# A preactivation convolution on one core: ScalarE seeds the residual into PSUM and evicts every tile, VectorE keeps the stencil, TensorE sums the pixels in four column strips

## The chip, the cores and the metric

One core of a Trainium2 chip runs the whole kernel. The metric is the device time of one execution in microseconds; three executions of the kernel before took 1667.69, 1667.95 and 1669.01 us, median 1667.95.

## The reference

For each of 16 images of 192 channels, 128 x 128 pixels, float32:

```python
g = _gn(x)                     # 32 groups of 6 channels, eps 1e-5
edges = conv(g, laplacian)     # per channel: 4*centre - up - down - left - right, zero padding
y = conv1x1(g + edges, merge_w) + merge_b[None, :, None, None]
x = x + y
```

Since the group's mean is subtracted before the zero padding, a pixel outside the image counts as the mean of x. The kernels work on raw x: the stencil is 5*centre minus the four neighbours, the division by the deviation is put into the weights (192 x 192), and the mean goes into a bias per output channel.

## The kernel before, in words

An image lies on 128 partitions as three streams: stream 0 is channels 0 to 127 in the upper 64 rows, stream 1 the same channels in the lower 64 rows, stream 2 channels 128 to 191, whose upper half of the image is on partitions 0 to 63 and whose lower half is on 64 to 127. A ring of six slots in SBUF holds 16 rows of each stream (a step `k`, four to an image); SP loads a slot anew once both stores out of it have landed. Work goes in eight subtiles `s` to an image, each of 8 rows of each stream, 3 x 1024 elements for a partition.

For subtile s+1, VectorE adds each pixel's upper and left-hand neighbours to a padded buffer `q` (`neighbours_inside`, L468), adds two shifted views of `q` into `z` (`neighbour_sum`, L481) and forms 5x minus that sum in `z` (`stencil`, L490), each in an instruction over two streams and one over the third. GpSimd fills the outer columns of `q` (`neighbours_edges`), ScalarE carries its last row to its first (`carry`, L375), and the next subtile waits for both. `z` has two buffers, `q` one.

For subtile s, TensorE multiplies `z` with the scaled weights in two halves `h` of 512 columns (`mix_to_a`, `mix_to_b`). A half has full 128 x 128 products, a pair on 64 rows each (L594, L595) and a pair of 64 columns each (L609, L610), and for stream 2 a product of x itself with the identity (L608), which adds the residual. VectorE evicts streams 0 and 1, adding bias and residual, in one instruction of 2048 elements (L500), into the ring; TensorE's next subtile waits for that (`m1_evacuated`). ScalarE evicts stream 2 (L383). SP stores from the ring.

The statistics of image n+1 are taken during image n: ScalarE sums each 2048 elements and their squares into `partials` (L328, 24 instructions to an image). After subtile 6 VectorE adds these up (`sum_partials`), TensorE averages them over the groups (`group_averages`), and ScalarE, GpSimd and VectorE make mean, deviation and scaled weights in turn (`mean_pads_and_std`, `variance`, `reciprocal_std`, `scale_weights_to_a`). For image 0 VectorE sums the pixels while the loads land.

Each engine goes through its own list in the order written. Images 1 to 14 are a loop on every engine, with ring places from registers; images 0 and 15 are written out.

Of the kernel before, what the change touches and what calls it, by code (L numbers as in the profile page):

```python
# [15 lines left out]
GROUPS = 32  # L16
# [5 lines left out]

# [8 lines left out]
ROWS = SLOT_ROWS + 2  # L31
# [10 lines left out]
QW = W + 1  # L42

# [3 lines left out]

# [3 lines left out]
PREP = 6  # L51


def conv_preact_kernel(nc: bass.Bass, x, w_lhst, bias_cols, group_avg, identity, out):
    x_flat = x.rearrange("b c h w -> b c (h w)")
    out_flat = out.rearrange("b c h w -> b c (h w)")
# [3 lines left out]
    with ExitStack() as ctx:  # L60
# [6 lines left out]
        def sem(name):  # L67
# [3 lines left out]
        q = sb("q", [P, STREAMS, SUB_ROWS + 1, QW])  # L71
        z = sb("z", [P, 2, STREAMS, SUB])

        unused = sb("unused", [P, SLOT_ROWS * W], U8)
        w_raw = sb("w_raw", [P, WTS])
        wts = sb("wts", [P, WTS])
        gavg = sb("gavg", [P, GAVG])
        ident = sb("ident", [P, P])

        pairs = sb("pairs", [P, 13, 2])  # L80
        (mean_square, square_mean, var, var_floor, var_eps, std, rstd0, rstd_sq, newton, newton_scaled, newton_factor,
         rstd, mean_rstd) = (pairs[:, n, :] for n in range(13))
        bias_raw = sb("bias_raw", [P, 2])
        bias = sb("bias", [P, 2])
        partials = sb("partials", [P, 2, STREAMS, STEPS])
        sums = sb("sums", [P, 2, 2])
        mean = sb("mean", [P, STREAMS])
        constants = sb("constants", [P, 3, 2])
        eps, minus_half, three_halves = (constants[:, n, :] for n in range(3))
# [8 lines left out]
        constants_ready = sem("constants_ready")  # L98
        loaded = [sem(f"loaded{k}") for k in range(STEPS)]
        first_loaded = [sem(f"first_loaded{t}") for t in range(2)]  # L100
        stored = sem("stored")
        partial_ready = sem("partial_ready")
        sums_ready = sem("sums_ready")
# [3 lines left out]
        prep_step = sem("prep_step")  # L107
        var_ready = sem("var_ready")
        var_floor_ready = sem("var_floor_ready")
        std_ready = sem("std_ready")  # L110
        rstd0_ready = sem("rstd0_ready")
        rstd_ready = sem("rstd_ready")
        mean_rstd_ready = sem("mean_rstd_ready")
        first_sums_ready = sem("first_sums_ready")
        q_inside_a_ready = sem("q_inside_a_ready")
        q_inside_b_ready = sem("q_inside_b_ready")
# [3 lines left out]
        weights_to_a_ready = sem("weights_to_a_ready")  # L120
        weights_to_b_ready = sem("weights_to_b_ready")
        bias_sums_ready = sem("bias_sums_ready")
        bias_ready = sem("bias_ready")
        q_edges_ready = sem("q_edges_ready")
        s_ready = sem("s_ready")
        s_a_ready = sem("s_a_ready")
        z_ready = sem("z_ready")
        m1_ready = sem("m1_ready")
        m2_ready = [sem(f"m2_ready{h}") for h in range(2)]
        m1_evacuated = sem("m1_evacuated")  # L130
        m2_evacuated = [sem(f"m2_evacuated{h}") for h in range(2)]


        def load_count(k):
            return 16 * (4 if k in (0, STEPS - 1) else 3)

        def landed(img, k):


            return load_count(k) * (img + 1) - (32 if k == STEPS - 1 else 0)  # L140

        STATS = 2 * STREAMS * STEPS

        CARRIES = SUBS - 1

        def slot(img, k, turn=0):

            base = ((img * STEPS + (k + turn)) % RING) * SLOT
            return ring[:, bass.ds(base, SLOT)].rearrange("p (t r c) -> p t r c", t=STREAMS, r=ROWS)

        def rows(img, s, first, count):

            r = 1 + (s * SUB_ROWS) % SLOT_ROWS + first
            return slot(img, s * SUB_ROWS // SLOT_ROWS)[:, :, r:r + count, :]

        def wait_past(engine, semaphore, count):

            if not isinstance(count, int) or count > 0:
                engine.wait_ge(semaphore, count)
# [3 lines left out]

        @block.sync
        def _(sp):
            def load(img, k):

                dst = slot(img, k)
                r0 = k * SLOT_ROWS - 1
                bot0 = 0 if k == 0 else 1  # L170
                bot1 = ROWS - 1 if k == STEPS - 1 else ROWS
                if 0 < k < STEPS - 1:
                    sp.dma_start(dst[:, 0:2, 1:ROWS, :].rearrange("p t r c -> p t (r c)"),
                                 x_half[img, 0:CA, :, (r0 + 1) * W:(r0 + ROWS) * W]).then_inc(loaded[k], 16)
                else:
                    own = isinstance(img, int) and img == 0 and k == STEPS - 1
                    top_loaded, bottom_loaded = first_loaded if own else (loaded[k], loaded[k])
                    sp.dma_start(dst[:, 0, 1:ROWS, :].rearrange("p r c -> p (r c)"),
                                 x_flat[img, 0:CA, (r0 + 1) * W:(r0 + ROWS) * W]).then_inc(top_loaded, 16)
                    sp.dma_start(dst[:, 1, bot0:bot1, :].rearrange("p r c -> p (r c)"),  # L180
                                 x_flat[img, 0:CA, (HALF + r0 + bot0) * W:(HALF + r0 + bot1) * W]
                                 ).then_inc(bottom_loaded, 16)
                sp.dma_start(dst[0:CB, 2, 1:ROWS, :].rearrange("p r c -> p (r c)"),
                             x_flat[img, CA:C, (r0 + 1) * W:(r0 + ROWS) * W]).then_inc(loaded[k], 16)
                sp.dma_start(dst[CB:P, 2, bot0:bot1, :].rearrange("p r c -> p (r c)"),
                             x_flat[img, CA:C, (HALF + r0 + bot0) * W:(HALF + r0 + bot1) * W]
                             ).then_inc(loaded[k], 16)

            def store(img, s, k=None):

                sp.wait_ge(m1_evacuated, img * SUBS + s + 1)
                src = rows(img, s, 0, SUB_ROWS)
                a, b = s * SUB, (s + 1) * SUB
                sp.dma_start(out_half[img, 0:CA, :, a:b],
                             src[:, 0:2, :, :].rearrange("p t r c -> p t (r c)")).then_inc(stored, 16)
                if k is not None:


                    before = k + RING - STEPS
                    sp.wait_ge(loaded[before % STEPS], landed(img + before // STEPS, before % STEPS))  # L200
                sp.wait_ge(m2_evacuated[1], img * SUBS + s + 1)
                sp.dma_start(out_half[img, CA:C, 0, a:b],
                             src[0:CB, 2, :, :].rearrange("p r c -> p (r c)")).then_inc(stored, 16)
                sp.dma_start(out_half[img, CA:C, 1, a:b],
                             src[CB:P, 2, :, :].rearrange("p r c -> p (r c)")).then_inc(stored, 16)

            def image(img, loads):
                for k in range(STEPS):
                    subs = SUBS // STEPS
                    for s in range(k * subs, (k + 1) * subs):  # L210
                        store(img, s, k if k in loads and s % subs == 0 else None)
                    if k in loads:

                        sp.wait_ge(stored, 48 * (img * SUBS + (k + 1) * subs))
                        ahead = k + RING
                        load(img + ahead // STEPS, ahead % STEPS)

            for t in range(RING):
                if t >= STEPS:

                    sp.wait_ge(loaded[t % STEPS], landed(0, t % STEPS))
                load(t // STEPS, t % STEPS)
                if t == 0:
                    sp.dma_start(w_raw[:, :], w_lhst).then_inc(consts_loaded, 16)
                    sp.dma_start(gavg[:, :], group_avg).then_inc(consts_loaded, 16)
                    sp.dma_start(ident[:, :], identity).then_inc(consts_loaded, 16)
                    sp.dma_start(bias_raw[:, :], bias_cols).then_inc(consts_loaded, 16)
            image(0, range(STEPS))
            with sp.Fori(1, B - 2) as img:
                image(img, range(STEPS))  # L230
            image(B - 2, range(RING - STEPS))
            image(B - 1, ())

            sp.wait_ge(stored, 48 * B * SUBS)


        @block.gpsimd
        def _(pool):
            def variance(img):
                pool.wait_ge(mean_square_ready, img + 1)  # L240
                pool.tensor_tensor(square_mean, mean[:, 1:3], mean[:, 1:3], ALU.mult).then_inc(prep_step, 1)
                pool.wait_ge(prep_step, img * PREP + 1)
                pool.tensor_tensor(var, mean_square, square_mean, ALU.subtract).then_inc(var_ready, 1)

            def reciprocal_std(img):

                pool.wait_ge(rstd0_ready, img + 1)
                pool.tensor_tensor(var_eps, var_floor, eps, ALU.add).then_inc(prep_step, 1)  # L250
# [425 lines left out]
```

## Time and profile before

| | |
|---|---|
| time, median of three runs | 1667.95 us |
| profiled execution, first to last instruction (span) | 1665.4 us |
| mean granted TensorE clock | 0.994 |
| VectorE busy | 1600.0 us, 96% |
| TensorE busy | 1556.7 us, 93% |
| ScalarE busy | 1001.4 us, 60% |
| GpSimd busy | 387.4 us, 23% |
| DMA, 415.93 MB | 74.5% of 16 engines' span, 250 GB/s |

The profiled execution has no time of its own beside its span: the runs' times lie 2.3 to 3.6 us above it, which is what lies ahead of the first and behind the last instruction. Busy shares are means over 16 images and a head and tail. Ends of matmuls are modelled, so distances between starts are the better measure of TensorE.

### The profile page before, as it was taken

What the parts mean: (1) busy time and instruction counts of PE and PEld (TensorE: products, weight loads), DVE (VectorE), ACT (ScalarE), POOL (GpSimd) and SP (SyncE); (2) the same over time, 40 slices, a digit from 0 to 9 for tenths busy, and PEclk for the clock granted to TensorE, in tenths of its full rate; (3) what the DMA queues carried; (4) which work ended last, traced back from release to release, by engine and by line L of the source; (5) the groups of instructions that cost most, each with busy time, mean ns of one, the idle gap of its engine ahead of it and who ended that gap; (6) DMA issues with size and microseconds to landing.
All of it is one profiled execution on the core that took longest, in us unless ns stands there. A gap on an engine that the chain in (4) does not pass through costs nothing.

```text
span 1665.4 us, 16993 instructions
## 1 busy us (share of the span) xinstructions
PE 1556.7 (93%) x4448; PEld 508.2 (31%) x4448; DVE 1600.0 (96%) x966; ACT 1001.4 (60%) x1322; POOL 387.4 (23%) x423
## 2 busy tenths in 40 slices
PE   0499999999999999999999999999999999999998
PEld 0133323333333333333333333333333333333322
DVE  5799999999999999999999999999999999999996
ACT  4476674748657476674747657475674648667311
POOL 0303114232221312114231221322114230231320
PEclk9999999999999999999999999999999999999999
DMA  9667778878777777868868777777878868777334
GB/s 315 206 222 259 265 241 274 273 236 274 260 250 273 261 256 255 272 238 274 274 236 275 258 253 272 258 261 252 269 243 273 273 238 275 255 262 267 127 114 151
DMA packets 84046, 415.93 MB, mean 250 GB/s; under 512 B 9920, under 2 KB 10304, under 8 KB 59456
## 3 DMA queue, kind: packets, MB, share of 16 engines
q1 hardware_dynamic: 84032, 415.77, 74.5%
q8 instruction: 6, 0.10, 0.0%
q14 instruction: 8, 0.07, 0.0%
HBM read 214.40 MB, written 201.33 MB: 250 GB/s over the span
## 4 chain that ended last, share of the span: by engine, by line
PE 40%; DVE 31%; issue 19%; ACT 5%; DMA 2%; DVEq 1%; SPq 1%; POOL 1%; ACTq 0%; POOLq 0%
DVE z L481 10%; DVE q L468 7%; PE m L607 7%; DVE ring L500 7%; PE m L609 7%; PE m L592 6%; PE m L594 6%; DVE z L490 6%; PE m L608 6%; PE m L593 5%; ACT unused L328 3%; DMA ring<-x_dram 2%; ACT q L375 1%; DVEq L468 1%; PE small L578 0%
## 5 line engine op out<-in xcount | busy, mean ns | idle before, releaser
L328 ACT ACTIVATE unused<-ring 128x2048 uint8 (+1 forms) x372 | 708.6, 1905 | 67.5 <-DMA ring<-x_dram 46.5
L481 DVE TENSOR_TENSOR z<-q 128x2048 f32<-128x2048 f32 (+1 forms) x256 | 437.5, 1749 | 27.3 <-POOL q L285 27.0
L490 DVE SCALAR_TENSOR_TENSOR z<-ring,z 128x2048 f32<-128x2048 f32 (+1 forms) x256 | 437.2, 1747 | 0.0
L468 DVE TENSOR_TENSOR q<-ring 128x2032 f32 (+3 forms) x256 | 433.9, 1735 | 0.0
L284 POOL TENSOR_TENSOR q<-ring,mean 128x24 f32<-128x24 f32 (+1 forms) x128 | 192.4, 1503 | 950.2 <-ACT q L375 945.3
L383 ACT ACTIVATE ring<-m,bias 128x512 f32 (+1 forms) x256 | 173.9, 683 | 252.5 <-PE m L610 252.1
L592 PE MATMUL m<-z,wts 128*128 128x512 f32 x512 | 287.3, 643 | 22.9 <-DVE ring L500 22.5
L500 DVE SCALAR_TENSOR_TENSOR ring<-m,bias,ring 128x2048 f32 (+1 forms) x128 | 299.7, 2341 | 8.9 <-PE m L595 8.9
L607 PE MATMUL m<-z,wts 128*128 128x512 f32 x512 | 290.0, 648 | 0.0
L594 PE MATMUL m<-z,wts 64*128 64x512 f32 x512 | 287.6, 641 | 0.0
L595 PE MATMUL m<-z,wts 64*128 64x512 f32 x512 | 287.5, 641 | 0.0
L609 PE MATMUL m<-z,wts 128*64 128x512 f32 x512 | 276.7, 622 | 0.0
L610 PE MATMUL m<-z,wts 128*64 128x512 f32 x512 | 276.7, 622 | 0.0
L608 PE MATMUL m<-ring,ident 128*128 (+1 forms) x512 | 265.7, 601 | 0.0
L593 PE MATMUL m<-z,wts 128*128 128x512 f32 x512 | 262.3, 594 | 0.0
L592 PEld LDWEIGHTS m<-z,wts 128*128 128x128 f32 x512 | 76.3, 188 | 215.4 <-issue 215.2
L375 ACT ACTIVATE q<-q 128x387 f32<-128x387 f32 x112 | 58.2, 520 | 133.6 <-DVE z L481 133.6
L608 PEld LDWEIGHTS m<-ring,ident 128*128 128x128 f32 x512 | 98.2, 192 | 123.8 <-issue 123.8
L593 PEld LDWEIGHTS m<-z,wts 128*128 128x128 f32 x512 | 97.6, 191 | 123.0 <-issue 123.0
L594 PEld LDWEIGHTS m<-z,wts 64*128 64x128 f32 x512 | 75.6, 185 | 194.9 <-issue 194.9
L607 PEld LDWEIGHTS m<-z,wts 128*128 128x128 f32 x512 | 76.2, 188 | 189.0 <-issue 188.7
L283 POOL TENSOR_TENSOR q<-ring 128x381 f32 (+1 forms) x16 | 59.5, 3719 | 267.9 <-ACT ring L344 201.9
(63 smaller groups left out, 590.2 us busy)
## 6 DMA issues: line engine op xcount, KB each, us to landing
out_dram<-ring SPq DMA_DIRECT2D x128, 1024.0 KB, 4.6
ring<-x_dram SPq DMA_DIRECT2D x32, 2176.0 KB, 8.6
out_dram<-ring SPq DMA_DIRECT2D x256, 256.0 KB, 4.8
ring<-x_dram SPq DMA_DIRECT2D x96, 544.0 KB, 10.3
ring<-x_dram SPq DMA_DIRECT2D x32, 1088.0 KB, 5.0
ring<-x_dram SPq DMA_DIRECT2D x16, 1152.0 KB, 7.8
ring<-x_dram SPq DMA_DIRECT2D x16, 1024.0 KB, 7.4
ring<-x_dram SPq DMA_DIRECT2D x16, 576.0 KB, 11.5
```

The lines of the kernel that those rows point to most:

```text
L328: act.activation(unused[:, :], slot(img, k, RING * kind)[:, t, 1:1 + SLOT_ROWS, :].rearrange("p r c -> p (r c)"), ACT.Square if kind else ...
L468: dve.tensor_tensor(q[:, t, 1:SUB_ROWS + 1, 1:W], x9[:, t, 0:SUB_ROWS, 1:W], x9[:, t, 1:SUB_ROWS + 1, 0:W - 1], ALU.add).then_inc(ready, 1)
L481: dve.tensor_tensor(zs[:, t, :, :], q[:, t, 0:SUB_ROWS, 0:W], q[:, t, 1:SUB_ROWS + 1, 1:QW], ALU.add).then_inc(ready, 1)
L490: op = dve.scalar_tensor_tensor(out=zs, in0=here[:, t, :], scalar=5.0, in1=zs, op0=ALU.mult, op1=ALU.subtract)
L500: dve.scalar_tensor_tensor(out=dst, in0=m1[:, :, :, :].rearrange("p t h c -> p t (h c)"), scalar=bias[:, 0:1], in1=dst, op0=ALU.add, op1=A ...
L592: pe.matmul(m1[:, 0, h, :], w_aa, zt[:, 0, :], start=True, stop=False)
L593: pe.matmul(m1[:, 1, h, :], w_aa, zt[:, 1, :], start=True, stop=False)
L594: pe.matmul(m1[:, 0, h, :], w_ba[0:CB, :], zt[0:CB, 2, :], start=False, stop=True)
L595: mm = pe.matmul(m1[:, 1, h, :], w_ba[CB:P, :], zt[CB:P, 2, :], start=False, stop=True)
L607: pe.matmul(m2[:, h, :], w_bb, zt[:, 2, :], start=True, stop=False)
L608: pe.matmul(m2[:, h, :], ident[:, :], xt, start=False, stop=False)
L609: pe.matmul(m2[0:CB, h, :], w_ab, zt[:, 0, :], start=False, stop=True)
```

## The change

ScalarE copies x of all three streams into the PSUM tile (`seed`), TensorE adds its products to what lies there (no product starts afresh, none multiplies by the identity), and ScalarE evicts all of it with the bias (`evacuate`). Each half `h` of 3 x 512 columns has one PSUM buffer, and ScalarE's order is: evict half 0, carry, seed half 0 of the next subtile, squares, evict half 1, seed half 1. TensorE sums the pixels of each 16-row step of the next image with 0/1 matrices of 32 columns, one for each of four runs of 4 rows, each into its own 32 partitions of one PSUM bank (48 products to an image). ScalarE only squares, in 8 instructions to an image (4096 or 2048 elements). VectorE does the stencil and the chain of the deviation, which GpSimd did; GpSimd keeps the outer columns, in one instruction. Weights and bias have two buffers; the upper pad row has a tile of its own, and two small loads to an image; the stores of a subtile wait for its second half. No loops are left in the program.

```diff
-        m1 = pb("m1", [P, 2, 2, TILE])
-        m2 = pb("m2", [P, 2, TILE])
+        m = pb("m", [P, 2, STREAMS, TILE])
+        pixel_sums = pb("pixel_sums", [P, TILE])
...
         def _(act):
+            def squares(n, k, part):
+                act.wait_ge(loaded[k], landed(n, k))
...
+                wait_past(act, partial_ready, number)
...
+                act.activation(unused[:, 0:size].rearrange("p (t f) -> p t f", t=2 - part), planes, ACT.Square,
+                               accum_out=partials[:, part, k:k + 1]).then_inc(partial_ready, 1)
...
+            def seed(n, s, h):
...
+                wait_past(act, evacuated[h], n * SUBS + s)
+                act.activation(m[:, h, :, :], tile_rows(n, s, h), ACT.Identity).then_inc(seeded[h], 1)
+            def evacuate(n, s, h):
+                act.wait_ge(summed[h], n * SUBS + s + 1)
...
+                act.activation(here[:, 0:2, :], m[:, h, 0:2, :], ACT.Identity, bias=bias[:, n % 2, 0:1])
+                act.activation(here[:, 2, :], m[:, h, 2, :], ACT.Identity,
+                               bias=bias[:, n % 2, 1:2]).then_inc(evacuated[h], 1)
+            squared_at = ((0,), (1,), (2,), (3,), (), (4,), (5, 6, 7), ())
...
+                    if more and s == SUBS - 1:
+                        means_and_pads(n + 1)
+                        bottom_pads(n + 1)
+                        deviation(n + 1)
+                    evacuate(n, s, 0)
+                    if following[0] < B:
+                        if following[1] < SUBS - 1:
+                            carry(*following)
+                        seed(*following, 0)
+                    if more:
+                        next_squares(n, s)
+                        if s == SUBS - 1:
+                            scale_weights(n + 1)
+                    evacuate(n, s, 1)
+                    if following[0] < B:
+                        seed(*following, 1)
         def _(dve):
...
+                        if s == SUBS - 2 and n + 1 < B:
+                            sum_runs(n + 1)
+                            sum_squares(n + 1)
+                    elif n + 1 < B:
+                        neighbours(n + 1, 0)
+                        variance(n + 1)
+                        top_neighbours(n + 1)
+                        neighbour_sum(n + 1, 0)
+                        reciprocal_deviation(n + 1)
+                        stencil(n + 1, 0)
         def _(pe):
+            def set_bits():      # six products into m, once, ahead of everything
...
+            def sum_pixels(n, k):
...
+                for t in range(STREAMS):
+                    of = gof[:, 0:GROUPS] if t < 2 else gof[:, GROUPS:GSUM]
+                    for run in range(RUNS):
...
+                        mm = pe.matmul(pixel_sums[run * GROUPS:(run + 1) * GROUPS, :], of, tile,
+                                       start=k == 0 and t == 0, stop=k == STEPS - 1 and t == STREAMS - 1,
+                                       tile_position=(0, run * GROUPS), skip_group_check=True)
...
+            pixels_at = ((0,), (1,), (), (), (), (2,), (3,), ())
...
+                    pe.wait_ge(z_ready, g + 1)
+                    pe.wait_ge(seeded[0], g + 1)
+                    whole(n, g, 0)
+                    half_rows(n, g, 0)
+                    half_columns(n, g, 0).then_inc(summed[0], 1)
+                    pe.wait_ge(seeded[1], g + 1)
+                    half_columns(n, g, 1)
+                    half_rows(n, g, 1)
+                    whole(n, g, 1).then_inc(summed[1], 1)
+                    if n + 1 < B:
+                        for k in pixels_at[s]:
+                            sum_pixels(n + 1, k)
+                        if s == SUBS - 2:
+                            group_averages(n + 1)
```

`whole` is three 128 x 128 products, `half_rows` and `half_columns` a pair each; `group_averages` waits for the sums of pixels, makes two products, waits for the sums of squares and makes the six of before.

## Rows read from the trace of the kernel before

**Rows 1.** The page: busy us (share of the span) and instructions; shares of the chain.
```profile
PE 1556.7 (93%) x4448; PEld 508.2 (31%) x4448; DVE 1600.0 (96%) x966; ACT 1001.4 (60%) x1322; POOL 387.4 (23%) x423
...
PE 40%; DVE 31%; issue 19%; ACT 5%; DMA 2%; DVEq 1%; SPq 1%; POOL 1%; ACTq 0%; POOLq 0%
```
**Rows 2.** Timeline of VectorE, one subtile (start us, us, instruction).
```profile
801.28 3.39 DVE L468 TENSOR_TENSOR q<-ring 128x2032 f32 x2
804.59 3.42 DVE L481 TENSOR_TENSOR z<-q 128x2048 f32<-128x2048 f32 x2
807.92 3.42 DVE L490 SCALAR_TENSOR_TENSOR z<-ring,z 128x2048 f32<-128x2048 f32 x2
811.26 2.35 DVE L500 SCALAR_TENSOR_TENSOR ring<-m,bias,ring 128x2048 f32 x1
813.52 2.27 DVE L468 TENSOR_TENSOR q<-ring 128x2032 f32 x1
```
**Rows 3.** Timeline of TensorE in the same subtile.
```profile
801.51 1.10 PE L592 MATMUL m<-z,wts 128*128 128x512 f32 x2 [0.41 <-DVE ring L500]
...
806.37 0.69 PE L594 MATMUL m<-z,wts 64*128 64x512 f32 x1
...
807.42 1.12 PE L607 MATMUL m<-z,wts 128*128 128x512 f32 x2
...
809.34 0.64 PE L609 MATMUL m<-z,wts 128*64 128x512 f32 x1
809.35 0.64 PE L610 MATMUL m<-z,wts 128*64 128x512 f32 x1
...
810.35 1.13 PE L607 MATMUL m<-z,wts 128*128 128x512 f32 x2
```
**Rows 4.** Groups by line and shape, ScalarE and VectorE (count | busy us, mean ns).
```profile
L328 ACT ACTIVATE unused<-ring 128x2048 uint8 x336 | 640.0, 1905 | 58.2 <-DMA ring<-x_dram 38.3 <-ACT unused L328 7.9
...
L383 ACT ACTIVATE ring<-m,bias 128x512 f32 x224 | 152.1, 683 | 184.5 <-PE m L610 184.1
...
L375 ACT ACTIVATE q<-q 128x387 f32<-128x387 f32 x112 | 58.2, 520 | 133.6 <-DVE z L481 133.6
...
L526 DVE TENSOR_REDUCE partials<-ring 128x1 f32<-128x2048 f32 x3 | 6.7, 2276 | 0.0
```
**Rows 5.** Timeline of ScalarE, one eviction and what follows it.
```profile
810.56 0.69 ACT L383 ACTIVATE ring<-m,bias 128x512 f32 x1 [1.99 <-PE m L610]
811.14 1.90 ACT L328 ACTIVATE unused<-ring 128x2048 uint8 x1
```
**Rows 6.** Timeline of TensorE around the group averages of one image.
```profile
848.28 0.22 PE L566 MATMUL small<-sums,gavg 128*64 128x2 f32 x1 [1.13 <-DVE sums L434]
...
849.14 1.12 PE L607 MATMUL m<-z,wts 128*128 128x512 f32 x2
```
**Rows 7.** Stretch behind it: length, busy us of PE, PEld, DVE, ACT, POOL, granted clock.
```profile
849.00:854.00 5.00, 5.00 (x13) 1.41 (x14) 4.80 (x3) 0.98 (x5) 3.23 (x1) 0.66 1.00 418
```
**Rows 8.** Timeline of TensorE: start of image 0 and of image 15.
```profile
67.85 2.07 PE L592 MATMUL m<-z,wts 128*128 128x512 f32 x2
...
1562.27 0.38 PE L578 MATMUL small<-pairs,w_raw 128*128 128x1 f32 x2
...
1563.41 1.12 PE L592 MATMUL m<-z,wts 128*128 128x512 f32 x2
```
**Rows 9.** Timeline: VectorE's last sum of image 0; ScalarE's last eviction and SP's last store.
```profile
49.73 0.15 DVE L434 TENSOR_REDUCE sums<-partials 128x2 f32<-128x8 f32 x1
...
1660.55 0.69 ACT L383 ACTIVATE ring<-m,bias 128x512 f32<-128x512 f32 x1 [2.24 <-PE m L610]
...
1661.79 0.60 SPq L204 DMA_DIRECT2D out_dram<-ring  x1
```
**Rows 10.** The page: DMA issues, KB each, us to landing.
```profile
out_dram<-ring SPq DMA_DIRECT2D x256, 256.0 KB, 4.8
```

More of the change, by code:

```diff
@@ L205, in store @@
                              src[CB:P, 2, :, :].rearrange("p r c -> p (r c)")).then_inc(stored, 16)
[L207 to L216, printed above, removed]
@@ L227, in _ @@
                     sp.dma_start(bias_raw[:, :], bias_cols).then_inc(consts_loaded, 16)
[L228 to L234, printed above, removed]
+            for n in range(B):
+                for s in range(SUBS):
+                    store(n, s)
+                    if s == 0 and n + 1 < B:
+                        sp.wait_ge(top_loaded, 32 * (n + 1))
+                        load_top(n + 1)
+                    ahead = n * STEPS + s // 2 + RING
+                    if s % 2 == 1 and ahead < B * STEPS:
+                        sp.wait_ge(stored, 48 * (n * SUBS + s + 1))
+                        an, ak = divmod(ahead, STEPS)
+                        sp.wait_ge(loaded[ak], landed(an - 1, ak))
+                        load(an, ak)
@@ L284, in neighbours_edges @@
-                pool.tensor_tensor(q[:, :, first:SUB_ROWS + 1, 0], up[:, :, :, 0], m, ALU.add)
-                pool.tensor_tensor(q[:, :, first:SUB_ROWS + 1, W], here[:, :, :, W - 1], m,
-                                   ALU.add).then_inc(q_edges_ready, 1)
-            def prepare(img):
-                neighbours_edges(img, 0)
-                variance(img)
-                reciprocal_std(img)
-            def image(img, last=False):
-                for s in range(1, SUBS):
-                    neighbours_edges(img, s)
-                if not last:
-                    prepare(img + 1)
@@ L299, in _ @@
[L299 to L307 removed]
+                    wait_past(pool, s_b_ready, g)
+                    pool.wait_ge(mean_ready, n + 1)
+                    pool.wait_ge(top_pads_ready, n + 1)
@@ L415, in _ @@
[L415 to L425 removed]
+                    act.wait_ge(loaded[0], landed(n, 0))
+                wait_past(act, evacuated[h], n * SUBS + s)
@@ new lines, in _, with next_squares @@
+            squared_at = ((0,), (1,), (2,), (3,), (), (4,), (5, 6, 7), ())
+            def next_squares(n, s):
+                for unit in squared_at[s]:
+                    squares(n + 1, unit // 2, unit % 2)
+            act.wait_ge(zeros_ready, 1)
+            act.wait_ge(bits_set, 1)
+            for k in range(STEPS):
+                for part in range(2):
+                    squares(0, k, part)
+                if k == 0:
+                    seed(0, 0, 0)
+                    seed(0, 0, 1)
@@ new lines, in _ @@
+            means_and_pads(0)
+            bottom_pads(0)
+            deviation(0)
+            carry(0, 0)
+            scale_weights(0)
+            for n in range(B):
+                more = n + 1 < B
+                for s in range(SUBS):
+                    following = (n, s + 1) if s + 1 < SUBS else (n + 1, 0)
+                    if more and s == SUBS - 1:
[14 more added lines that the diff above has]
+                        seed(*following, 1)
@@ L505, in image @@
+            dve.wait_ge(loaded[1], landed(0, 1))
+            neighbours(0, 0)
+            sum_runs(0)
+            sum_squares(0)
+            variance(0)
+            top_neighbours(0)
+            neighbour_sum(0, 0)
+            reciprocal_deviation(0)
+            stencil(0, 0)
+            dve.wait_ge(consts_loaded, 80)
+            for n in range(B):
                 for s in range(SUBS):
-                    if s < SUBS - 1:
-                        neighbours_inside(img, s + 1)
-                        neighbour_sum(img, s + 1)
+                    if s + 1 < SUBS:
+                        neighbours(n, s + 1)
@@ L537, in _ @@
[L537 to L548 removed]
+                            total_bias(n)
@@ L563, in group_averages @@
+            def group_averages(n):
+                pe.wait_ge(run_sums_ready, n + 1)
+                wait_past(pe, bias_ready, n)
+                for part in range(2):
+                    pe.matmul(group_stats[:, part, 0:1], gmean[:, part * P:(part + 1) * P], run_sums[:, :],
+                              start=part == 0, stop=True, skip_group_check=True)
+                pe.wait_ge(square_sums_ready, n + 1)
+                a, b = square_sums[:, 0:1], square_sums[:, 1:2]
                 ba = GAVG_AA + GAVG_BB
@@ L613, in image @@
+            group_averages(0)
+            for n in range(B):
                 for s in range(SUBS):
+                    g = n * SUBS + s
                     if s == 0:
-                        mean_through_weights(img)
-                    pe.wait_ge(z_ready, img * SUBS + s + 1)
-                    mix_to_a(img, s, 0)
-                    mix_to_a(img, s, 1)
-                    mix_to_b(img, s, 0)
-                    if s == SUBS - 2 and not last:
-                        group_averages(img + 1)
```

597 lines of the change are left out of this document (260 added, 337 removed).

## The prediction, made before the changed kernel was run

> **What bounds the kernel now.** I read the page first [rows 1]: VectorE is busy 96% of the span, TensorE 93%, ScalarE 60%; the chain of waits is shared by TensorE (40%) and VectorE (31%), so these two hand work to each other. The timelines of one subtile show how. VectorE [rows 2] goes 801.28, 804.59, 807.92, 811.26, 813.52 without a gap: 12.24 us, of which the eviction (L500) is the last 2.26 and the stencil 9.98. TensorE [rows 3] waits 0.41 us for that eviction and is at work for the rest. A change that takes L500 from VectorE therefore frees 2.26 us of a subtile only if TensorE also gets shorter.
>
> From start to start [rows 3], two 128 x 128 products take 809.34 - 807.42 = 1.92 us (0.96 each), a pair on 64 rows 807.42 - 806.37 = 1.05, a pair of 64 columns 810.35 - 809.34 = 1.01; the second of that pair starts 0.01 us after the first, so two column strips do run side by side. An image lasts (1563.41 - 67.85)/15 = 99.7 us [rows 8]; what lies ahead is 67.85, what follows the last start is 1665.4 - 1563.41 = 102.0.
>
> **The change, part by part.** *TensorE.* The identity product goes, two to a subtile. What is left is 6 x 0.96 + 2 x 1.05 + 2 x 1.01 = 9.88 us a subtile. Added are 48 pixel products to an image, 12 to a step. No row shows four strips. If the four of a step and stream run side by side, a foursome costs what the column pair costs, 1.01; if one after another, 4 x 0.96 = 3.84; below, no less than 0.96. I take 1.01, since the pair, the nearest row, shows no loss from a second stream: 3.05 us a step. In whole images: 8 x 9.88 + 4 x 3.05 + bias products 1.14 [rows 8] + group averages 0.86 [rows 6] and two more products, some 0.6: 93.8 us. TensorE becomes the busiest engine.
>
> *VectorE.* 8 x 9.98 = 79.8, plus the sum over 512 pixel sums (a quarter of L526's 2276 ns [rows 4] and some overhead: 0.65), the top row, and some ten two-element instructions at 0.15 [rows 9] and, an estimate, 0.1 for each one's wait on the one before: 84 us.
>
> *ScalarE.* Between 387 elements at 520 ns and 2048 at 1905 [rows 4] the slope is 0.83 ns an element. So 1024 elements from PSUM cost 0.683 + 0.43 = 1.11 us, a seed of 1536 1.48, squares of 4096 3.61 and 0.2 to read the sum out. Neighbours overlap by 0.1 (L383 lasts 0.69, the next starts 0.58 later [rows 5]). A subtile is 2 x (1.01 + 0.58) + 0.43 + 2 x 1.4 = 6.4 us without squares; squares come to 3.83 (4096) or 2.13 (2048), 23.8 an image; means, pads, root and weights some 3.4. Together 78 us. The bounds of a seed are the rows on either side, 0.68 and 1.91: -1.5 to +0.9 us a subtile.
>
> *GpSimd* loses the deviation's chain and keeps one instruction a subtile, beside the stencil, with some 3 us to spare there. *Transfers* stay at 26 MB an image, a load is issued two steps ahead and needed at least one subtile after its landing, and SP's added waits stand behind stores that were waited for anyway: nothing. If that cover goes, it is one store's landing, 4.8 us [rows 10], a step. *Unrolling*: the rows show no gap at the loops' ends, so nothing is gained; more code is fetched, and I cost that at nothing (image 0, straight code before, runs its subtiles like any other; exposed, a fetch would cost about a small landing, 4.8 us).
>
> *One image, subtiles 0 to 5.* Subtiles 0, 1 and 5 carry a pixel step: 3 x (9.88 + 3.05) = 38.8, TensorE's; ScalarE's 6.4 + 3.8 fits beside it. In subtile 2 ScalarE is last: seed of half 1 waits behind 4096 squares, 6.4 + 3.8 and its waits, 10.5. Subtiles 3 and 4 go at VectorE's or TensorE's 9.95. Sum 69.2.
>
> *Subtiles 6 and 7, from the start of 6 to the start of the next image.* Here the statistics end, and nearly all is one chain. TensorE ends half 0 at 4.95; ScalarE evicts it (5.2 to 6.8), seeds half 0 of 7 (8.2), then squares three times, 2.1 + 3.8 + 2.1: 16.3. VectorE, idle since about 4.5 because `sum_runs` stands in its list and waits for the pixels (12.95 + 0.2), sums the squares at 16.55, does the neighbours of the next image (19.9), three small steps (20.7), the top row (21.2), waits for GpSimd's edges (21.8), neighbour sum (25.15), five small steps (26.3), stencil: `z` at 29.7. TensorE, behind the same sums, is idle but for small products from 12.95 to 16.6, averages until 17.5, and then does subtile 7. After a shorter idle time in that place (1.13 us and 0.86 us of small products [rows 6]) the granted clock was 0.66 over 5 us [rows 7], between the levels of 1.2 and 2.4 GHz: 1.7 us lost. I take the same loss (0 to 4): 17.5 + 9.9 + 1.7 = 29.1, bias products 30.2. Both chains end within half a microsecond, so neither clock nor VectorE alone would give much back. The image: 69.2 + 30.2 = 99.4 us, against 99.7. What VectorE and TensorE save in six subtiles, the serial end of the statistics takes back.
>
> *Head.* ScalarE may not seed until the six set-up products are done (loads at 16, products at the low clock, 2.07 us in place of 1.12 [rows 8]: about 24), then 23.8 + 2.9 us: 50.6, as VectorE's sums now (49.73 [rows 9]). Pixels of step 3, at the low clock, end about 51.5; sums, products, means and pads 55, top row and edges 56.4, neighbour sum, small steps, stencil: start of image 0 at 64.4, then 2 us lost at the low clock.
>
> *Last image and tail.* No squares, no pixels: 7 x 10.0 + 9.9 = 79.9, last eviction 1.85 (one instruction of 512 before, which starts 4.9 us ahead of the end [rows 9]), three stores instead of two behind it, 2.0 and the landing 4.8: 88.6, against 102.0.
>
> Sum: 64.4 + 2 + 15 x 99.4 + 88.6 = 1646 us of span, against 1665.4: -19.4. The median of the runs, 1667.95, lies 2.55 above the span: **1648.5**.
>
> *A rule against the change.* Evictions now wait for one engine: 512 columns of stream 2 took ScalarE 0.683 [rows 4], streams 0 and 1 VectorE 2.26 [rows 2]. The Trainium skill, "TensorEngine Tiling (Array Packing)", section PSUM Bottleneck, says that packing speeds up TensorE and not the eviction, and to use ScalarE and VectorE both. By that rule rival 2 would hold; the rows give ScalarE 78 us and TensorE 94, which speaks for the row.
>
> **Rivals.** *1, slower: four strips run two at a time.* For it: no row has four; the pair is all that is shown. Against it: a second strip cost nothing. Step 6.05 instead of 3.05, +3.0 in subtiles 0, 1 and 5 and +0.5 in subtile 6 (where 16.55 covers most): +9.5 an image, 1648.5 + 15 x 9.5 = 1791. It decides from a step of about 3.5 us on, 1.17 a foursome, where the gain of 19 is used up (15 x 3 x 0.45). *1b, strips partly side by side*, 1.25 a foursome, 3.75 a step: +2.1 an image, 1680. The skill's "TensorE: Matmul & The Clock Gate", Part 3, gives 3.07 for four packed products; by it a foursome is 4 x 0.96 / 3.07 = 1.25, an estimate; no row here shows it.
>
> *2, slower: ScalarE becomes the bound.* For it: seven instructions a subtile with a wait each, one PSUM buffer a half, in-order. If each costs 0.15 more, subtile 2 gets +1.0 and the chain of 6 and 7 +1.9: +2.9 an image, 1692. Against: 16 us to spare an image. It decides from 0.07 an instruction on.
>
> *3, faster: the end of the statistics is hidden better* (squares done before subtile 6 needs them, clock held): TensorE's 93.8 and 2 idle, 15 x 3.6 less: 1595. Against it: ScalarE's order is fixed, the three squares are in front of VectorE's sum.
>
> *4, the change doesn't do what it says:* accumulation on seeded PSUM slower than a product written afresh. The second products of each group already accumulate and show no more than 0.96, so I leave it no share.
>
> **Chances.** Forecast 0.55, its own range 1615 to 1680; rival 1 0.10, 1b 0.10, 2 0.15, 3 0.10. No change is within 0.2%, 1664.6 to 1671.3, about what a measurement of this kernel can tell. Of the forecast 0.43 lies below, 0.08 in it, 0.04 above; with rival 3 faster is 0.53; 1b and 2 give 0.02 more to no change: 0.10; slower 0.37. The range leaves out rival 1 and the far ends of 2 and 3: 1595 to 1715.
>
> **What would show it.** Right: VectorE's q-z-z cycle at 10.0 without an eviction; foursomes of pixel products with starts within 0.05 us and 1.0 apart; subtile 2 with TensorE waiting for a seed; VectorE idle some 8 us in subtile 6 for the pixel sums, then 3 for the squares; image starts 99 to 100 us apart. Wrong: pixel steps of 6 us (rival 1), ScalarE without idle time (2), image starts below 97 (3), or idle time of TensorE ended by loads.

## The result, and the profile of the changed kernel

The changed kernel takes 1596.95 us (median of four runs, 1593.36 to 1600.37), the kernel before 1668.28 in the same comparison (1667.69 to 1669.01): ratio 0.9573, 95% interval 0.9557 to 0.9589. It is 4.3% faster where 1.2% was forecast. The span of the profiled execution is 1591.6 us, 54.4 less than the 1646 of the sum.

The page of the changed kernel answers to [rows 1]: busy time of each engine, and the shares of the chain that ended last (PE is TensorE, PEld its loads of weights, DVE VectorE, ACT ScalarE, POOL GpSimd).

```profile
PE 1476.1 (93%) x5548; PEld 515.2 (32%) x5548; DVE 1333.0 (84%) x960; ACT 1230.0 (77%) x1298; POOL 186.1 (12%) x165
...
PE 63%; ACT 19%; DMA 8%; DVE 4%; issue 3%; SPq 2%; POOL 0%; DVEq 0%; ACTq 0%; POOLq 0%
```

VectorE gave up 267 us of work and left the chain (31% to 4%); TensorE holds it. TensorE has 1100 matmul instructions more than before and is busy 81 us less.

The timeline of TensorE over a pixel step and subtile 2, with the starts of subtiles 4 and 5, answers to [rows 3] (start us, us, instruction; x4 are four passes in a row, and one product is two passes; the second strips of the pairs are left out).

```profile
664.76 2.78 PE L486 MATMUL pixel_sums<-ring,gof 128*32 128x512 f32 x24 [0.61 <-DMA ring<-x_dram]
667.48 1.98 PE L529 MATMUL m<-z,wts 128*128 128x512 f32 x4
669.30 1.02 PE L530 MATMUL m<-z,wts 128*128 128x512 f32 x2
670.25 0.69 PE L537 MATMUL m<-z,wts 64*128 64x512 f32 x1
...
671.31 0.64 PE L545 MATMUL m<-z,wts 128*64 128x512 f32 x1
...
673.17 0.69 PE L537 MATMUL m<-z,wts 64*128 64x512 f32 x1
...
674.23 1.98 PE L529 MATMUL m<-z,wts 128*128 128x512 f32 x4
676.05 1.02 PE L530 MATMUL m<-z,wts 128*128 128x512 f32 x2
676.91 1.88 PE L529 MATMUL m<-z,wts 128*128 128x512 f32 x4
678.63 1.02 PE L530 MATMUL m<-z,wts 128*128 128x512 f32 x2
...
682.63 0.64 PE L545 MATMUL m<-z,wts 128*64 128x512 f32 x1 [0.91 <-ACT m L299]
...
687.38 1.88 PE L529 MATMUL m<-z,wts 128*128 128x512 f32 x4
...
696.71 1.88 PE L529 MATMUL m<-z,wts 128*128 128x512 f32 x4
```

Three things are to be seen. Twelve pixel products (24 passes) take 667.48 - 664.76 = 2.72 us, 0.91 a foursome: four strips run side by side. The subtile takes 676.91 - 667.48 = 9.43, not 9.88; subtile 4, which has full products and no pixel step on either side, takes 696.71 - 687.38 = 9.33. And where two full products stand with another full product behind them, they take 1.72, 0.86 each (676.91 to 678.63), while a full product with a pair behind it takes 0.95 (669.30 to 670.25).

ScalarE's groups (count, busy us, mean ns, idle time before them) answer to [rows 4]:

```profile
L306 ACT ACTIVATE ring<-m,bias 128x1024 f32<-128x1024 f32 x256 | 284.1, 1110 | 315.7 <-PE m L546 278.7
...
L299 ACT ACTIVATE m<-ring 128x1536 f32<-128x1536 f32 x256 | 372.1, 1454 | 4.5
...
L307 ACT ACTIVATE ring<-m,bias 128x512 f32<-128x512 f32 x256 | 174.5, 682 | 0.0
```

TensorE at the starts of images 0 and 15, which answers to [rows 8]:

```profile
65.49 3.75 PE L529 MATMUL m<-z,wts 128*128 128x512 f32 x4 [1.56 <-issue]
...
1504.93 1.98 PE L529 MATMUL m<-z,wts 128*128 128x512 f32 x4
```

An image lasts (1504.93 - 65.49)/15 = 95.96 us. The boundary of one image follows, first on VectorE, then on TensorE, then as a stretch (length; busy us of PE, PEld, DVE, ACT, POOL; granted clock; DMA share; GB/s).

```profile
721.23 0.69 DVE L362 TENSOR_REDUCE run_sums<-pixel_sums 128x1 f32<-128x512 f32 x1 [6.17 <-PE pixel_sums L486]
724.84 0.16 DVE L358 TENSOR_REDUCE square_sums<-partials 128x2 f32<-128x8 f32 x1 [2.91 <-ACT unused L260]
724.91 3.39 DVE L402 TENSOR_TENSOR q<-ring 128x2032 f32<-128x2032 f32 x2
...
736.22 1.31 DVE L432 SCALAR_TENSOR_TENSOR z<-ring,z 128x1024 f32<-128x1024 f32 x1
```

```profile
721.98 0.61 PE L496 MATMUL small<-run_sums,gmean 128*128 128x1 f32 x4 [0.81 <-DVE run_sums L362]
725.05 0.22 PE L503 MATMUL small<-square_sums,gavg 128*64 128x1 f32 x1 [2.47 <-DVE square_sums L358]
...
725.92 3.62 PE L529 MATMUL m<-z,wts 128*128 128x512 f32 x4
729.37 1.02 PE L530 MATMUL m<-z,wts 128*128 128x512 f32 x2
```

```profile
725.00:738.40 13.40, 13.35 (x51) 6.13 (x52) 12.64 (x16) 10.03 (x19) 2.48 (x4) 0.87 0.56 175
```

VectorE waits 6.17 us for pixel sums and 2.91 for squares; TensorE, idle or at small products from 721.1 on, starts subtile 7 with two products that take 3.45 us instead of 1.82, at a granted clock of 0.87 over the stretch, between the levels of 1.2 and 2.4 GHz. All 15 boundaries of the changed kernel have such a slow start.

### The profile page after: what moved, and what is told of

It reads as the page before. It is cut to its first block, busy times and chain, and to the rows that moved or that the text cites. A ratio compares the mean times of both kernels' runs of the same rounds, so it can differ in the third digit from the quotient of the medians.

```text
span 1591.6 us, 15011 instructions
## 1 busy us (share of the span) xinstructions
PE 1476.1 (93%) x5548; PEld 515.2 (32%) x5548; DVE 1333.0 (84%) x960; ACT 1230.0 (77%) x1298; POOL 186.1 (12%) x165
## 4 chain that ended last, share of the span: by engine, by line
PE 63%; ACT 19%; DMA 8%; DVE 4%; issue 3%; SPq 2%; POOL 0%; DVEq 0%; ACTq 0%; POOLq 0%
PE m L529 22%; PE m L537 12%; ACT unused L260 11%; PE m L545 10%; PE m L530 10%; PE pixel_sums L486 7%; DMA ring<-x_dram 6%; ACT ring L306 4%; ACT m L299 3%; DMA out_dram<-ring 2%; ACT ring L307 2%; DVE z L419 1%; DVE q L402 1%; DVE z L429 1%; DVE z L422 1%
## 5 line engine op out<-in xcount | busy, mean ns | idle before, releaser
L306 ACT ACTIVATE ring<-m,bias 128x1024 f32<-128x1024 f32 x256 | 284.1, 1110 | 315.7 <-PE m L546 278.7
L402 DVE TENSOR_TENSOR q<-ring 128x2032 f32<-128x2032 f32 (+1 forms) x256 | 441.1, 1763 | 66.6 <-ACT q L293 38.0
L299 ACT ACTIVATE m<-ring 128x1536 f32<-128x1536 f32 x256 | 372.1, 1454 | 4.5
L260 ACT ACTIVATE unused<-ring 128x4096 uint8<-128x4096 f32 (+1 forms) x128 | 353.0, 2758 | 6.4 <-DMA ring<-x_dram 3.2
L419 DVE TENSOR_TENSOR z<-q 128x2048 f32<-128x2048 f32 x128 | 291.9, 2280 | 8.5 <-POOL q L242 8.5
L429 DVE SCALAR_TENSOR_TENSOR z<-ring,z 128x2048 f32<-128x2048 f32 x128 | 291.8, 2280 | 0.0
L242 POOL TENSOR_TENSOR q<-ring,mean 128x48 f32<-128x48 f32 x128 | 177.6, 1388 | 961.0 <-ACT q L293 807.9
L486 PE MATMUL pixel_sums<-ring,gof 128*32 128x512 f32 x1536 | 183.2, 611 | 17.0 <-DMA ring<-x_dram 16.8
L307 ACT ACTIVATE ring<-m,bias 128x512 f32<-128x512 f32 x256 | 174.5, 682 | 0.0
L432 DVE SCALAR_TENSOR_TENSOR z<-ring,z 128x1024 f32<-128x1024 f32 x128 | 158.4, 1237 | 0.0
```

Of the source, the lines that this page charges most:

```text
L260: act.activation(unused[:, 0:size].rearrange("p (t f) -> p t f", t=2 - part), planes, ACT.Square, accum_out=partials[:, part, k:k + 1]).th ...
L299: act.activation(m[:, h, :, :], tile_rows(n, s, h), ACT.Identity).then_inc(seeded[h], 1)
L306: act.activation(here[:, 0:2, :], m[:, h, 0:2, :], ACT.Identity, bias=bias[:, n % 2, 0:1])
L402: dve.tensor_tensor(q[:, t, 1:QROWS, 1:W], x9[:, t, 0:SUB_ROWS, 1:W], x9[:, t, 1:QROWS, 0:W - 1], ALU.add).then_inc(ready, 1)
L419: dve.tensor_tensor(zs[:, part_a, :, :], q[:, part_a, 0:SUB_ROWS, 0:W], q[:, part_a, 1:QROWS, 1:QW], ALU.add).then_inc(s_a_ready, 1)
L429: dve.scalar_tensor_tensor(out=z[:, g % 2, part_a, :], in0=here[:, part_a, :], scalar=5.0, in1=z[:, g % 2, part_a, :], op0=ALU.mult, op1=A ...
```

## The experiments

**Is it the order of the products?** The kernel before changes between full products, pairs on 64 rows and pairs of 64 columns eight times a subtile. The changed kernel does so four times, since the second half runs in the mirrored order of the first and two halves meet on full products. Theory S: each change costs about 0.2 us, and that is the miss. Rival R: full products are faster for another reason (no product starts afresh). Two kernels restore changes and leave all else.

e1, six changes:

```diff
-                    half_columns(n, g, 1)
+                    whole(n, g, 1)
                     half_rows(n, g, 1)
-                    whole(n, g, 1).then_inc(summed[1], 1)
+                    half_columns(n, g, 1).then_inc(summed[1], 1)
```

> The changed kernel, with half 1 in the order of half 0 (whole, rows, columns): TensorE changes between full products, products on 64 rows and products of 64 columns six times a subtile instead of four; the products are the same. Theory S (each change costs TensorE about 0.2 us, and that is what made its subtile 9.43 us instead of my 9.88): +0.42 us a subtile, 2.5 to 3.4 us an image, 1637 to 1651 us. Rival R (a product is shorter because nothing is multiplied by the identity and no eviction by VectorE is waited for; order is nothing): 1597 +- 4 us.

e2, eight changes, in both halves (`whole` given the streams):

```diff
-                    whole(n, g, 0)
+                    whole(n, g, 0, (0,))
                     half_rows(n, g, 0)
+                    whole(n, g, 0, (1, 2))
                     half_columns(n, g, 0).then_inc(summed[0], 1)
```

> As e1, but with eight changes a subtile, as many as the kernel before had (first full product, rows, two full products, columns, in both halves). Theory S: twice e1's cost, +0.84 us a subtile, 5 to 7 us an image: 1677 to 1709 us, so the changed kernel would be no faster than the one before. Rival R: 1597 +- 4 us.

e1 took 1615.34 us (ratio to the kernel before 0.9684, 0.9668 to 0.9700), e2 1646.28 (0.9870, 0.9853 to 0.9886). The changed kernel, with four, 1596.95. TensorE in e1, then in e2:

```profile
676.47 1.98 PE L529 MATMUL m<-z,wts 128*128 128x512 f32 x4
...
686.15 1.98 PE L529 MATMUL m<-z,wts 128*128 128x512 f32 x4
```

```profile
710.35 1.12 PE L530 MATMUL m<-z,wts 128*128 128x512 f32 x2
711.40 0.69 PE L537 MATMUL m<-z,wts 64*128 64x512 f32 x1
...
712.46 1.98 PE L530 MATMUL m<-z,wts 128*128 128x512 f32 x4
714.38 0.64 PE L545 MATMUL m<-z,wts 128*64 128x512 f32 x1
...
720.42 1.12 PE L530 MATMUL m<-z,wts 128*128 128x512 f32 x2
```

The subtile takes 9.33 us with four changes (subtile 4 of the changed kernel), 9.68 with six and 10.07 with eight: 0.175 and 0.185 us a change. The 9.43 of subtile 2 is no measure of this, since the pixel step in front of it has a tiling of its own and adds a change. A change of weights alone costs nothing that shows: the last full product of a subtile and the first of the next have different weights, and their starts are 0.86 apart (676.05 to 676.91). In e2 one full product between two changes takes 1.05, and two in a row take 1.92, as they do in [rows 3], though all accumulate on seeded PSUM and none multiplies by the identity: R falls. S holds in kind and nearly in price. Both times still lie below S's ranges. Where a pixel step stands between two subtiles there is a change in any case, so e1 and e2 add fewer there; and of some 8 x 0.64 = 5.1 us of TensorE an image that e2 loses, about 3.3 ((1646.3 - 1597.0)/15) reach the end.

**Would the order alone have helped the kernel before?** e6 is the kernel before with the same mirrored order, four changes a subtile; the diff shows one of its two functions.

```diff
-                pe.matmul(m1[:, 0, h, :], w_aa, zt[:, 0, :], start=True, stop=False)
-                pe.matmul(m1[:, 1, h, :], w_aa, zt[:, 1, :], start=True, stop=False)
-                pe.matmul(m1[:, 0, h, :], w_ba[0:CB, :], zt[0:CB, 2, :], start=False, stop=True)
+                if h == 0:
+                    pe.matmul(m1[:, 0, h, :], w_aa, zt[:, 0, :], start=True, stop=False)
+                    pe.matmul(m1[:, 1, h, :], w_aa, zt[:, 1, :], start=True, stop=False)
+                pe.matmul(m1[:, 0, h, :], w_ba[0:CB, :], zt[0:CB, 2, :], start=h == 1, stop=h == 0)
...
                 if h == 1:
+                    pe.matmul(m1[:, 0, h, :], w_aa, zt[:, 0, :], start=False, stop=True)
```

> The kernel before, with only the order of its products changed so that TensorE changes four times a subtile instead of eight. Theory V (before, VectorE without a gap sets the pace): TensorE's 0.8 us a subtile are lost in waiting, 1655 to 1669 us. Rival (TensorE's order alone would have given the gain): 0.4 us or more a subtile, 1615 us or less.

1666.88 us, ratio 0.9998 (0.9988 to 1.0008): nothing. TensorE in e6:

```profile
813.60 1.10 PE L593 MATMUL m<-z,wts 128*128 128x512 f32 x2 [0.96 <-DVE ring L500]
...
825.84 1.10 PE L593 MATMUL m<-z,wts 128*128 128x512 f32 x2 [0.96 <-DVE ring L500]
```

The subtile stays at 12.24 us, VectorE's of [rows 2]; the wait for its eviction grows from 0.41 [rows 3] to 0.96. TensorE is busy 1489.1 us in place of 1556.7 in a span that is the same to 0.7 us: what it saved became idle time.

**Is VectorE's relief needed?** e5 gives VectorE a sum over two streams in each subtile, about as long as the eviction that it lost. Theory V: VectorE bounds again. Rival: it has slack.

```diff
+                dve.tensor_reduce(extra[:, 2 * g:2 * g + 2], here[:, part_a, :], AX.X, ALU.add)
```

> The changed kernel, with a sum over 2048 elements added to VectorE's list in each subtile (nobody uses it): VectorE gets back about the 2.3 us a subtile that the eviction took from it before, TensorE and ScalarE stay as they are. Theory V (both VectorE's relief and TensorE's are needed): VectorE at 12.26 us a subtile bounds again, an image of 103 to 106 us, 1730 to 1765 us, slower than before since the serial end of the statistics stays. Rival (TensorE alone bounds the changed kernel, VectorE's relief is slack): 1597 to 1630 us.

1758.42 us, ratio 1.0538 (1.0516 to 1.0559), as theory V has it. TensorE in e5 starts a subtile every 12.18 us and waits for `z`:

```profile
646.91 1.98 PE L531 MATMUL m<-z,wts 128*128 128x512 f32 x4 [2.58 <-DVE z L434]
...
659.09 3.54 PE L531 MATMUL m<-z,wts 128*128 128x512 f32 x4 [2.58 <-DVE z L434]
```

So the gain has two halves: with VectorE relieved and eight changes left the kernel gains 1.3% (e2), with four changes and VectorE as before nothing (e6), with both 4.3%.

**What do the strips give?** e3 exchanges the loops over strips and streams; each strip then gets its three products in a row.

```diff
-                for t in range(STREAMS):
-                    of = gof[:, 0:GROUPS] if t < 2 else gof[:, GROUPS:GSUM]
-                    for run in range(RUNS):
+                for run in range(RUNS):
+                    for t in range(STREAMS):
+                        of = gof[:, 0:GROUPS] if t < 2 else gof[:, GROUPS:GSUM]
```

> The changed kernel, with the two loops of the pixel products exchanged: three products in a row go to the same column strip, then three to the next; the sums are the same. Theory F (a product must wait for the one before it in its strip, and none behind it starts earlier): strips overlap only where one run follows another, a step of about 9 us instead of 2.7, 20 to 25 us an image, 1880 to 1970 us. Rival (each strip takes its own products in turn, order is nothing): 1597 +- 4 us.

1708.79 us, ratio 1.0240 (1.0212 to 1.0267): slower than before. Neither expectation fits. A step of e3:

```profile
713.59 5.43 PE L486 MATMUL pixel_sums<-ring,gof 128*32 128x512 f32 x24
718.95 1.98 PE L529 MATMUL m<-z,wts 128*128 128x512 f32 x4
```

The step is 5.36 us, between four in turn (12 x 0.86 = 10.3) and four at once (2.72), as if about two strips ran at a time. Why just that is open. It is what rival 1 priced: 2.6 us a step made the change a loss.

**What is the boundary worth?** Five kernels move work around subtiles 6 and 7. e8 moves one of the three squares of subtile 6 into subtile 5:

```diff
-            squared_at = ((0,), (1,), (2,), (3,), (), (4,), (5, 6, 7), ())
+            squared_at = ((0,), (1,), (2,), (3,), (), (4, 5), (6, 7), ())
```

> The changed kernel, with one of the three squares of subtile 6 (2048 elements, 2.1 us) moved to subtile 5, where ScalarE has time beside a pixel step. Theory C (subtiles 6 and 7 are one chain from the last squares over the group averages to the next image's stencil): everything behind comes 2.1 us earlier, less some 0.3 us in subtile 5, 1.7 to 2.1 us an image, 1565 to 1572 us. Rival (TensorE's own work, 91 busy of 95.7 us an image, sets the end; the squares are beside it): 1594 to 1600 us.

1560.29 us, ratio 0.9355 (0.9340 to 0.9371), 36.7 below the changed kernel: theory C, a little more than expected. TensorE at two boundaries of e8:

```profile
240.05 0.22 PE L503 MATMUL small<-square_sums,gavg 128*64 128x1 f32 x1
...
240.91 1.98 PE L529 MATMUL m<-z,wts 128*128 128x512 f32 x4
...
252.65 2.76 PE L529 MATMUL m<-z,wts 128*128 128x512 f32 x4 [1.20 <-issue]
...
335.11 3.35 PE L529 MATMUL m<-z,wts 128*128 128x512 f32 x4
...
347.29 1.98 PE L529 MATMUL m<-z,wts 128*128 128x512 f32 x4
```

The wait for squares (2.47 us) is gone. Subtile 7 starts at full speed at the first of these boundaries (240.91) and slowly at the second (335.11); in the first case TensorE then waits 1.20 us ahead of the next image, whose first products are slow instead (252.65). Subtile 7 starts slowly at 8 of the 15 boundaries, in no regular order, and behind image 0 an image lasts 92.5 to 94.7 us from start to start (347.29 - 252.65 = 94.64).

e9 is e8 with `group_averages` behind the first full products of subtile 7 and `neighbours` of the next image ahead of VectorE's two sums, so that TensorE never stands idle for the averages; the diff shows the new place of the averages alone:

```diff
                     whole(n, g, 0)
+                    if s == SUBS - 1 and n + 1 < B:
+                        group_averages(n + 1)
```

> As e8; besides, TensorE makes the group averages after the three full products of subtile 7, instead of waiting for the sums in front of them (its idle 0.8 and 2.5 us of that place go, and with them the stretch at a clock of 0.87), and VectorE does the next image's first neighbours before it waits for the sums, not after. Theory C: the next stencil ends 2.5 to 3 us earlier than in the changed kernel, an image of 92.9, 1552 to 1560 us; mean granted clock up from 0.963 to 0.98 or more. Rival (the idle time and low clock cost nothing, since the stencil's chain ends later anyway): as e8, to within 5 us.

1579.66 us, ratio 0.9468 (0.9452 to 0.9484): 19.4 slower than e8, against both expectations. The averages come later, and so the means and `z` of the next image: VectorE, which has done the neighbours by then, waits for the means (47.3 us in all, 1.6 in e8). TensorE in e9 stands idle ahead of that image:

```profile
729.26 3.75 PE L529 MATMUL m<-z,wts 128*128 128x512 f32 x4 [2.27 <-DVE z L432]
```

e10 is e9 with ScalarE's `means_and_pads(n + 1)` ahead of its last seed of subtile 6, not behind it; the call at the start of subtile 7 goes:

```diff
                     evacuate(n, s, 1)
+                    if more and s == SUBS - 2:
+                        means_and_pads(n + 1)
                     if following[0] < B:
                         seed(*following, 1)
```

> As e9; besides, ScalarE makes the means and the upper pads before it seeds half 1 of subtile 7, not after. Theory C: another 1.2 us an image from the chain, 1535 to 1545 us. Rival (the seed is late then and TensorE waits for it in half 1 of subtile 7): no gain or a loss of 1 us an image, 1555 to 1575 us.

1560.85 us, ratio 0.9342 (0.9295 to 0.9389): in the rival's range; it gives back what e9 lost and no more. Its runs spread from 1548 to 1565 with the granted clock: 0.985 in the fastest, 0.973 to 0.976 in the others. In the profiled one, images 1 to 3 start at full speed and last 92.3 us, the later ones start slowly and last 93.8 to 94.0; why they differ is open.

e11 is e10 with the squares where ScalarE has room, `((0, 1), (2,), (3,), (), (), (4, 5), (6, 7), ())`, so that none of 4096 elements stands in front of the seed for which TensorE waited at 682.63.

> As e10; besides, the squares go where TensorE has a pixel step: none of 4096 elements in subtile 2, two in subtile 0, one in 1, the small one in 2, none in 3. If the 0.9 us that TensorE waits for a seed in subtile 2 or 3 is ScalarE's squares: another 0.6 to 0.9 us an image, 1522 to 1535 us. If the load of the second step, which pixel steps of subtile 1 already wait for (0.6 us), now stops ScalarE too: nothing or up to 1 us an image lost.

1540.78 us, ratio 0.9236 (0.9221 to 0.9252): 20 less than e10, 1.3 us an image; the time is above the range, which was counted from an e10 faster than it came out. TensorE's waits for half 1's seeds fall from 18.6 us in e10 to 7.1; slow image starts fall from 12 of 15 to 5, which would account for the rest. The gap ahead of the next image is still there. TensorE in e11, at two image starts:

```profile
436.44 1.95 PE L530 MATMUL m<-z,wts 128*128 128x512 f32 x4 [1.65 <-issue]
...
528.11 3.56 PE L530 MATMUL m<-z,wts 128*128 128x512 f32 x4 [1.65 <-issue]
```

The gap is the same 1.65 us ahead of every image, but only every third image (5 of 15) starts slowly and lasts 93.1 us instead of 91.7. The granted clock is 1.00 in the 4 us from 436 and 0.58 in the 4 us from 528.

e12 fills this gap: ahead of each image, between its bias products and the wait for `z`, TensorE does the first pixel step of the image after it, and the first squares move one subtile on.

```diff
-            squared_at = ((0, 1), (2,), (3,), (), (), (4, 5), (6, 7), ())
+            squared_at = ((), (0, 1), (2,), (3,), (), (4, 5), (6, 7), ())
...
-            pixels_at = ((0,), (1,), (), (), (), (2,), (3,), ())
+            pixels_at = ((), (1,), (), (), (), (2,), (3,), ())
...
                         mean_through_weights(n)
+                        if n + 1 < B:
+                            sum_pixels(n + 1, 0)
```

> As e11, with the first pixel step moved in front of subtile 0 of the image, where TensorE waited 1.65 us for the stencil and then ran half of a subtile at the low clock; the squares of subtile 0 go to 1. Theory K (idle time there lowers the clock, and work in its place keeps it): mean granted clock above 0.99, the step of 2.7 us nearly free, less 0.9 us for a seed that waits for squares: 1.5 to 3.5 us an image less than e11, 1488 to 1518 us. Rival (the load of that step lands too late for the earlier place, TensorE waits for it and the gap is only moved): 1541 us or more.

1523.46 us, ratio 0.9127 (0.9108 to 0.9146), the best version of all. The direction is K's, the size smaller (17 us, 1.2 an image), and the time falls between the two ranges. TensorE, and the chain that ended last:

```profile
521.59 2.78 PE L487 MATMUL pixel_sums<-ring,gof 128*32 128x512 f32 x24
524.30 1.98 PE L530 MATMUL m<-z,wts 128*128 128x512 f32 x4
...
1433.82 2.60 PE L530 MATMUL m<-z,wts 128*128 128x512 f32 x4 [1.66 <-issue]
```

```profile
PE 39%; ACT 26%; DMA 23%; DVE 5%; SPq 4%; issue 2%; POOL 1%; DVEq 0%; ACTq 0%; POOLq 0%
```

Images 1 to 14 all start at full speed. Image 15, behind which no image follows, has no pixel step in the gap: the 1.66 us of idle time are back, and so is the slow start (1433.82). The mean granted clock of the span is 0.988 (0.963 in the changed kernel, 0.983 in e11), a little below the 0.99 that K asked for. Of the 17 us, the five slow starts of e11 make some 7 (5 x 1.45, an estimate); the rest is idle time filled. Transfers, 8% of the chain in the changed kernel, are 23% of it here, and TensorE's pixel steps wait for loads 14 times (twice in e11): loads are late next.

## Why the prediction was right in direction and wrong in size

| step | forecast us | measured us |
|---|---|---|
| TensorE, a subtile without waits | 9.88 | 9.33 to 9.53 |
| pixel step | 3.05 | 2.72 |
| subtiles 0, 1, 5 of the image from 642.31 | 38.8 | 37.3 |
| subtiles 2, 3, 4 | 30.4 | 29.2 |
| subtiles 6 and 7 | 30.2 | 29.2 |
| 15 images, with image 0's low clock | 1493 | 1439.4 |
| head | 64.4 | 65.5 |
| last image and tail | 88.6 | 86.7 |

**The step that failed** is the term "6 x 0.96 + 2 x 1.05 + 2 x 1.01 = 9.88 us a subtile". The 0.96 was read from [rows 3], where full products stand two by two between pairs, so each price held part of a change of tiling. The new order of the products was in the diff, and I costed it at nothing. It halves the changes: with the 9.43 of subtile 2, 8 x 0.45 = 3.6 us of TensorE an image. e2 puts the changes back and takes 1646.3, 49 us more than the changed kernel, where the forecast was 51.5 too long. That these two nearly agree is partly luck: e2's subtile is 10.07, 0.19 over my term (the identity products take 0.86 each with them and not 0.96, since the changes beside them stay), and its pixel step is 0.33 under. By the rows of the image in the table, 3.7 us shorter than forecast, the products make some 2.8 (an estimate: 1.1 in subtiles 0, 1 and 5, 1.2 in 2 to 4, 0.5 in 7) and the three pixel steps of subtiles 0, 1 and 5 make 1.0; the averages come 0.4 earlier, and 0.6 is lost where a pixel step waits for its load (664.76), which I had put at nothing. The Trainium skill, "TensorEngine Tiling (Array Packing)", section Key Properties, says that a change of tiling mode drains TensorE. The runs agree that a change costs time, 0.175 and 0.185 us in e1 and e2; that it is a drain no run here shows.

**Pixel step**: right in kind (side by side, starts close together), mis-sized by 0.33, since the pair's 1.01 held a change of tiling too (three foursomes of 1.01 are 3.03; the 3.05 was rounded up). Rivals 1 and 1b fall for the order written in the kernel; e3 shows that another order brings rival 1 about. The Trainium skill, "TensorE: Matmul & The Clock Gate", Part 3, has its 3.07 from four products packed by rows; for these four, packed by columns, it is not borne out: four single products would take 4 x 0.86 = 3.44, the foursome took 0.91, a factor of 3.8.

**VectorE**: sized rightly, 10.08 us from `q` to `q` (forecast 9.98) without an eviction, where [rows 2] have 12.24. VectorE of the changed kernel:

```profile
684.74 3.48 DVE L402 TENSOR_TENSOR q<-ring 128x2032 f32<-128x2032 f32 x2
...
694.82 3.48 DVE L402 TENSOR_TENSOR q<-ring 128x2032 f32<-128x2032 f32 x2
```

e5 and e6 show that both engines had to get shorter, as [rows 2, 3] were read.

**ScalarE**: the seed was forecast at 1.48 us and took 1.454, the evictions at 1.11 and 0.68 and took 1.110 and 0.682. Rival 2 falls; ScalarE waited 278.7 us for TensorE. Its late seed showed in subtile 3 (0.91 us of wait), not in 2, because it comes behind the squares begun in 2.

**Subtiles 6 and 7**: the chain was as told: pixel sums awaited by VectorE (6.17 us; I said 8), squares next (2.91; I said 3), `z` at 737.5, 28.7 after the start of 6 (29.7), and a low clock at subtile 7 that cost 3.45 - 1.82 = 1.6 us (1.7). "Neither clock nor VectorE alone would give much back" was not put to the test, but it passed over what both wait for: all of that chain hangs behind the squares, and e8, which only moves one of them, brings both engines forward and gains 37 us, 2.4 an image.

**Rival 3** named a time near the measured one, 1595, for a reason that did not hold: the end of the statistics was not hidden better in the changed kernel. The sign given for it, image starts less than 97 us apart, came (95.96), since a shorter subtile makes it too. e8 to e12 do what it describes, and end at 1523.

## What to carry to other kernels

A duration read from a trace holds the neighbours it had there: before a matmul's price is multiplied, look whether the change alters what stands next to it, above all its tiling, and write consecutive groups in mirrored order so that like meets like. An edit that shortens one of two engines that are equally late shows nothing by itself (e6), and the same edit is worth 3% once the other engine is relieved. A gap at a boundary is best filled with work that is needed anyway (e12); moving what waits there (e9) can delay what is awaited.

## What the runs showed of the hardware that was not expected

A change of tiling costs 0.175 to 0.185 us. Products for one column strip, three in a row, take 5.36 us a step where strips in turn take 2.72 (e3). After gaps in which TensorE was idle or had only products of one column, the next four passes often took 2.6 to 3.8 us in place of 1.98, and the slow stretch moved with the gap: at the start of subtile 7 in the changed kernel (15 of 15 boundaries, 4.8 us without full products from 721.1 on), at either place in e8, ahead of the next image in e9 (13 of 15) and e11 (5 of 15). In e12 the gap is filled, and images 1 to 14 start at full speed; image 15, with the gap, does not. A gap alone does not settle it: in e11 the same 1.65 us are followed by ten starts at full speed and five slow ones. What decides between the two is open.
